# Two engines instead of one issue the mask stores of a deformable convolution: SyncE the first source rows, GpSimd the second, and the offsets' store goes ahead of the next projection's

### What is the reference?

```python
x = x + L0(_gn(x)) ;  x = x + L1(_gn(x))
# L0:
xproj  = inp @ in_w + in_b                       # projection, 512 -> 512, kept for sampling
x1     = gelu(layernorm(depthwise3x3(x)))        # over the channels of a pixel
offset = x1 @ off_w + off_b                      # 16 groups x 9 points x 2
mask   = softmax((x1 @ mask_w + mask_b), 9 points)
out    = sum over 9 points of mask * bilinear(xproj, point + offset)
out    = out @ out_w + out_b
```

### What was edited?

`store_cells` loses its loop over h and takes it as an argument. SP stores h = 0 (32 transfers per chunk), counted in `cell_out`. POOL stores h = 1 (32 per chunk), counted in `cell_last`, in its own loop: the inverse root and the clearing of `cell_acc` for chunk c, then the stores of chunk c-1. In the first image POOL waits ahead of them for the zeroing of that part of `cell_d`. The last chunk's two halves stay POOL's, behind the barrier. ACT waits for both semaphores before it copies into `cell_row`. SP stores the offsets of chunk c ahead of the projection of chunk c+1. The store of `zero_d` moves from SP to the very start of POOL, and SP waits for it before the first barrier.

```diff
-        def store_cells(eng, c, cg, out_of):
+        def store_cells(eng, c, cg, out_of, h):
             for k in range(TILES):
                 eng.wait_ge(row_ready, led(cg * TILES + (k + 1)))
-                for h in range(2):
-                    for q in range(EIGHT):
...
+                for q in range(EIGHT):
...
@@ sync
-            sp.dma_start(zero_d, zeros).then_inc(zero_out, 16)
...
+            sp.wait_ge(cell_last, 16)
             barrier(sp, 1)
...
                 store_projection(0, n * CHUNKS)
                 with sp.Fori(0, CHUNKS - 1) as c:
+                    store_offsets(c, c + n * CHUNKS)
                     store_projection(c + 1, c + (n * CHUNKS + 1))
-                    store_offsets(c, c + n * CHUNKS)
                     if n == 0:
                         sp.wait_ge(fill_out, c * (16 * FILLS) + 16 * FILLS)
                         fill(c + 1)
-                    store_cells(sp, c, c + n * CHUNKS, cell_out)
+                    store_cells(sp, c, c + n * CHUNKS, cell_out, 0)
...
                 sp.wait_ge(cell_out, led(CELLS_OUT * (n + 1) * (CHUNKS - 1)))
+                sp.wait_ge(cell_last, 16 + CELLS_OUT * (CHUNKS - 1 + n * (CHUNKS + 1)))
@@ gpsimd
             pool.memset(zeros, 0.0).then_inc(zero_ready, 1)
+            pool.wait_ge(zero_ready, 1)
+            pool.dma_start(zero_d, zeros).then_inc(cell_last, 16)
...
-                with pool.Fori(0, CHUNKS) as c:
+
+                def clear_cells(c):
                     inverse_root(var[:, :], TILES, c + (POW_IMAGE * n + 3))
                     held(pool, row_ready, led(c * TILES + n * (CHUNKS * TILES)))
                     pool.memset(cell_acc, 0.0).then_inc(cell_zero, 1)
+
+                clear_cells(0)
+                with pool.Fori(1, CHUNKS) as c:
+                    clear_cells(c)
+                    if n == 0:
+                        held(pool, fill_out, c * (16 * FILLS))
+                    store_cells(pool, c - 1, c + (n * CHUNKS - 1), cell_last, 1)
...
-                store_cells(pool, CHUNKS - 1, (n + 1) * CHUNKS - 1, cell_last)
+                for h in range(2):
+                    store_cells(pool, CHUNKS - 1, (n + 1) * CHUNKS - 1, cell_last, h)
@@ scalar
                     act.wait_ge(cell_out, led(cg * CELLS_OUT - n * CELLS_OUT))
+                    held(act, cell_last, cg * CELLS_OUT + (n * CELLS_OUT + 16))
```

More of the change, by code:

```diff
@@ L316, in conv_preact_program @@
         kept = prep[:, 112:114]
-        CELLS_OUT = 16 * TILES * 2 * EIGHT
+        CELLS_OUT = 16 * TILES * EIGHT
+        FILLS = CHUNK_PAIRS * W_PAIR // (P * 2 * C)
         def led(count):
@@ L352, in load_weights @@
                 eng.dma_start(dst, src).then_inc(w_in[slot], 16)
-        def store_cells(eng, c, cg, out_of):
+        def store_cells(eng, c, cg, out_of, h):
             for k in range(TILES):
                 eng.wait_ge(row_ready, led(cg * TILES + (k + 1)))
-                for h in range(2):
-                    for q in range(EIGHT):
[L359 to L363, removed]
+                for q in range(EIGHT):
+                    at = PLACE[k // 2] * W_PAIR + k % 2 * W_ROW + h * W_SOURCE + q * (EIGHT * TG + TG)
+                    dst = bass.AP(tensor=cell_d.tensor, offset=c * (CHUNK_PAIRS * W_PAIR) + at,
+                                  ap=[[W_EIGHT, P // EIGHT], [EIGHT * TG, WIN - 1], [1, TG]])
+                    src = cell_row[q:P - EIGHT + q + 1:EIGHT, k, :].rearrange("p (e h f) -> p e h f", e=WIN, h=2)[:, 0:WIN - 1, h]
+                    eng.dma_start(dst, src).then_inc(out_of, 16)
         PH_CELLS, PH_SAMPLE, PH_FAR, PH_OUT, PH_L1 = range(5)
@@ L415, in _ @@
                 sp.wait_ge(wp_out[k], 16 * len(range(k, GROUPS_W, 4)))
-            sp.wait_ge(zero_out, 16 * (PROWS - SIDE + 1))
+            sp.wait_ge(zero_out, 16 * (PROWS - SIDE))
+            sp.wait_ge(cell_last, 16)
             barrier(sp, 1)
@@ L424, in _ @@
                 sp.dma_start(in_b_sb[0:1, :], in_b.rearrange("(a c) -> a c", a=1)).then_inc(l0w_in, 16)
-                FILLS = CHUNK_PAIRS * W_PAIR // (P * 2 * C)
                 def fill(c):
@@ L494, in _ @@
                     feed(0, s, True, True)
-                sp.wait_ge(cell_last, CELLS_OUT * (n + 1))
+                sp.wait_ge(cell_last, 16 + CELLS_OUT * (n + 1) * (CHUNKS + 1))
                 with sp.Fori(1, PAIRS // 8 - 1) as i:
@@ L827, in _ @@
                 collect(0, 0, 0, True)
-                act.wait_ge(cell_last, CELLS_OUT * (n + 1))
+                act.wait_ge(cell_last, 16 + CELLS_OUT * (n + 1) * (CHUNKS + 1))
                 collect(1, 1, 0, False)
```

### What does the profiler show before the change?

One profiled execution on the slowest core, in us unless ns is written; L12 is line 12 of the kernel. 1 busy time (PEld: TensorE's weight loads), 2 busy tenths in 40 slices (PEclk: granted clock), 3 DMA queues, 4 the chain that ended last, 5 costly groups with the idle time before them and its releaser, 6 DMA issues. The chain is left out here.

```text
span 3403.3 us, 40606 instructions
## 1 busy us (share of the span) xinstructions
PE 2855.8 (84%) x13578; PEld 1401.8 (41%) x13578; DVE 1446.8 (43%) x1464; ACT 696.9 (20%) x818; POOL 398.4 (12%) x418
## 2 busy tenths in 40 slices
PE   3887887837999969998968887885599996999898
PEld 3633333314555524443423333332355653444343
DVE  7269788872121215200223989788231122340000
ACT  0233434320100111001013434343001101210010
POOL 0100100014000003300130010101400000140001
PEclk9898888878999989999989888887799997999999
DMA  8303433335545421100510112121645433020000
GB/s 248 111 16 98 138 96 93 93 98 165 140 110 143 109 78 59 65 12 13 121 43 13 40 52 60 52 51 49 174 105 132 126 108 111 30 81 22 16 10 31
DMA packets 225455, 281.84 MB, mean 83 GB/s; under 512 B 138044, under 2 KB 143063, under 8 KB 223641
## 3 DMA queue, kind: packets, MB, share of 16 engines
q1 hardware_dynamic: 174357, 181.98, 19.2%
q10 hardware_dynamic: 36612, 60.50, 5.9%
q0 software_dynamic: 14336, 37.24, 3.4%
HBM read 179.66 MB, written 129.28 MB: 91 GB/s over the span
## 5 line engine op out<-in xcount | busy, mean ns | idle before, releaser
L1113 PE MATMUL ps<-R 128*32 128x128 f32 x8192 | 628.8, 480 | 126.8 <-DMA R<-in_out_w 126.8
L1113 PEld LDWEIGHTS ps<-R 128*32 128x32 f32 x8192 | 406.7, 129 | 351.1 <-issue 148.8
L1178 PE MATMUL ps<-H,R 128*128 x1152 | 498.7, 593 | 0.0
L1524 DVE SCALAR_TENSOR_TENSOR R<-ps,chan_sb,R 128x512 f32<-128x512 f32 x64 | 129.0, 2214 | 704.4 <-PE ps L1090 704.4
L1074 PE MATMUL ps<-R 128*128 128x432 f32 x512 | 223.0, 601 | 141.2 <-ACT R L749 141.2
L1178 PEld LDWEIGHTS ps<-H,R 128*128 128x128 f32 x1152 | 216.4, 189 | 280.9 <-issue 280.9
L1635 DVE TENSOR_TENSOR R<-R 128x512 f32<-128x512 f32 x64 | 44.4, 696 | 602.3 <-ACT R L875 582.2
L1038 PE MATMUL ps<-H,R 128*128 (+1 forms) x576 | 255.0, 602 | 32.4 <-POOL R L575 32.4
L1172 PE MATMUL ps<-H,R 128*128 x512 | 231.4, 614 | 50.4 <-DMA R<-edge_d 28.9
L1476 DVE TENSOR_TENSOR R<-R 128x1600 f32<-128x1600 f32 x144 | 261.2, 1823 | 4.4
L1481 DVE TENSOR_TENSOR R<-R 128x1600 f32<-128x1600 f32 x144 | 261.9, 1819 | 0.5
(11 more groups left out here) (161 smaller groups left out, 2127.1 us busy)
## 6 DMA issues: line engine op xcount, KB each, us to landing
cell_d<-zero_d SPq DMA_DIRECT2D x56, 512.0 KB, 8.6
cell_d<-R SPq DMA_DIRECT2D x896, 28.0 KB, 1.8
R<-cell_d SPq DMA_DIRECT2D x396, 56.0 KB
R<-cell_d ACTq DMA_DIRECT2D x372, 56.0 KB
R<-proj_d SPq DMA_DIRECT2D x70, 256.0 KB, 4.2
H<-in_x SPq DMA_DIRECT2D x8, 2048.0 KB, 21.8
proj_d<-R SPq DMA_DIRECT2D x64, 256.0 KB
R<-in_x ACTq DMA_DIRECT2D x16, 1024.0 KB, 6.6
```

Source lines behind the costliest of these rows:

```text
L1113: ins = pe.matmul(ps[j * GC:(j + 1) * GC, pr, ct * P:(ct + 1) * P], p_ring[:, slot, g * GC:(g + 1) * GC], w_ring[pr % 2][:, :, :, t, g], s ...
L1178: ins = pe.matmul(ps[:, bank, :], w, src[:, t, bass.ds(row + ky, ROWS), kx:kx + SIDE], start=(q == 0), stop=(not border and q == len(terms ...
L1524: ins = dve.scalar_tensor_tensor(out=buf[:, o, :], in0=ps[:, 4 + o, :], scalar=chan_sb[:, o, 12:13], in1=buf[:, o, :], op0=ALU.add, op1=AL ...
```

### How fast was the old version?

| what | value |
|---|---|
| median of three runs | 3402.54 us (3400.71 to 3403.42) |
| the profiled execution | 3405.1 us, of which 3403.3 us are the span of the trace |
| mean granted TensorE clock | 0.924 of full speed |
| PE busy | 84% |
| DVE busy | 43% |
| ACT busy | 20% |
| POOL busy | 12% |
| cells stage of image 0 | from about 132 to 778 us |
| cells stage of image 1 | from about 1763 to 2410 us |

### What happened to the run time?

The kernel now needs 1.6% less time.

The changed kernel took 3348.26 us in the median of four runs (3342.85 to 3361.03), the kernel before 3402.5 (3400.71 to 3403.42). The ratio is 0.984, with a 95% interval of 0.982 to 0.986: 54 us faster, where 48.8 were forecast. The profiled execution took 3345.26 us, its span 3343.6, at a mean granted TensorE clock of 0.934.

A forecast was written before the change was run, and what follows sets the result against it. SP's issue of mask stores was taken to hold back projection and offsets, above a free period of 68.70 us. Chunks 46.5, barrier 3.5, launch -1.2 sum to 48.8 us: 3402.5 to 3353.7 us, 80% range 3346 to 3376.

The forecast's parts named there:

- What bounds the kernel: Chunk loop: SP's mask stores delay projection and offsets; moving half and reordering gains 46.5 us over both images.
- The free period: Chunk period with SP out of the way, set by DVE's sums, the gelu and PE's offset product: 68.70 us.
- The end of the stage: From the last inverse root: 4.0 us gained in image 0; barrier released by ACT instead of SP, 1.5 + 2.0 us.
- POOL's price: POOL's 32 mask stores per chunk: 0.55 us each, bounds 0.55 and 1.49, costing nothing up to 1.245.
- The rival that POOL becomes the bound: POOL's loop: stores at 1.49 us lengthen twelve periods by 7.8 us each, 94 us in all, 3448 us; chance 7%.
- DVE pays: DVE's depthwise steps slow beside POOL's stores, 1.1 us per chunk, some 15 us, 3369 us; chance 12%.
- The new order: SP's queue: offsets' store ahead of the next projection, which then waits behind the mask; claimed to cost nothing.
- both stalls should go: Chunk loop: ACT's copy waiting on the projection's store (172.7 us in all) and DVE on the offsets' store (67.7) both end.
- The rival that nothing changes: DMA engines: the stores' bytes, not their issue, hold the projection back; time stays between 3399 and 3402 us; chance 4%.
- The launch: Kernel start: `zero_d` goes ahead of the inputs PE's first real product waits for; 1.2 us lost, bounds 0 and 2.4.
- The sum: Whole kernel: 46.5 + 3.5 - 1.2 = 48.8 us gained, median 3402.5 to 3353.7 us, 1.4% faster.

The follow-up runs named there:

- the second run: The changed kernel run again, unedited, on another chip, against the kernel before: 3353.18 us in the median of five, ratio 0.984.
- The run with 37 us more: The changed kernel with 44 useless clearings of an unused buffer on POOL behind its 32 stores per trip: 3537.78 us, ratio 1.041 to the kernel before.

### Why was the prediction right, point by point?

- **What bounds the kernel.** Right. The free period was taken from one place, 68.70 us, and is 68.23 to 68.49 in both traces of the change in all but the first of the six periods of each image. The reason given for that place is not quite so: in the kernel before, SP did store masks in that period, from 274.39 to 322.53 us. What was free are the copies that it rests on (250.79 to 260.37), which lie ahead of the first mask stores; the first copy that stood for long, at 331.35 after 11.84 us, falls into the next period. The chunk of image 1 called the one with the longest held copy isn't that either: it stood 11.74 us, another one, ending at 1973.42, 12.09. Neither changes the forecast. The term was 0.3 us per period too high: image 0 gained 436.63 - 410.49 = 26.1 us (forecast 24.4), image 1 430.23 - 410.41 = 19.8 (forecast 18.0). It is the mis-sized term, 3.5 us of the 5.4 that the forecast fell short. On the chip of the second run the medians differ by 51.8 us with the same periods, so part of the 5.4 is scatter from run to run.
- **The end of the stage.** From the last inverse root to the barrier 5.8 us were gained in image 0 and 2.3 in image 1, together 8.1; the forecast had 4.0 + 1.5 + 2.0 = 7.5. The barrier is released by ACT, whose last copy ends at 744.60. `w_ring[0]` is clear at 713.59, and SP has its loads and the last offsets out at 720.68, over 20 us ahead of the barrier, as forecast.
- **POOL's price.** The bounds were 0.55 and 1.49 us. It is 0.53 beside a busy DVE, just below the lower bound. The rows of the indirect transfer were the wrong kin; why those take longer beside DVE was not tried. The trace agrees here with the Trainium skill (SBUF — State Buffer, section Who interferes with whom), which lets a two-input operation of VectorE meet GpSimd's reads and not its writing of descriptors.
- **The rival that POOL becomes the bound.** It didn't, with 22.6 us of room. The run with 37 us more shows that its price was too low: it counted twelve periods and left out the end of each stage, where the clearing of `w_ring[0]` comes as late as POOL does.
- **DVE pays.** Refuted: 10.68 us beside POOL's stores, 10.69 alone in the earlier trace rows. Beside the steps that took 11.80 stood arithmetic of POOL's (line 575, which reads SBUF) and a clearing, no issue; which of the two slowed them was not separated.
- **The new order.** Forecast as costing nothing. True once the split is there; the forecast counted it under "both stalls should go", and the run with the order alone shows that it ends DVE's stall and lengthens ACT's, by 10 us of periods in all.
- **The rival that nothing changes.** Refuted: the bytes are the same and the wait is gone. Its sentence on the Trainium skill stands as weighed (DMA: Bandwidth & Descriptors, section Issuing engines are not separate DMA queues): a second issuer only saves issue time, and here that was all that was wanted; 16 stores less, 12 us of it, were enough. For one such store the saving is 0.75 us beside 1.8 from issue to landing (median of SP's stores before); what counted is that there are 64 of them in a row.
- **The launch.** Forecast as 1.2 us lost. Ten profiles against two give 0.8 to 1.5, within their scatter of 3 us: not settled.
- **The sum.** The chunks and the ends gained 46.0 + 8.1 = 54.1 us. The profiled execution gained 59.8. The 5.7 left over lie outside the periods: 1.3 ahead of the first barrier, 0.9 in the first chunks, and the rest in stages that the change doesn't touch: 2.2 lost between the two cells stages and 5.6 gained behind the second. In the second profile, 3350.9 us with the same periods, they cancel: 3405.1 - 54.1 = 3351.0. That this agrees to 0.1 us is luck, since the launch alone varies by 2.8 us in ten profiles.

### What carries over to other kernels?

An engine that issues many small transfers is a resource like any other: add up its issue time per period, and compare the first thing behind it with the time at which that thing is due. The split pays until the queue is early, here by 3 us with a quarter of the stores moved; more brings nothing, and the receiving engine has its own room, read as the idle time ahead of its next step on the path, in its worst period (here 1.1 us with all 64 stores, where the next chunk had 4.2) and at the end of the stage too. Changing the order in this queue while it was late moved the stall instead of ending it.

### What did the runs show of the hardware?

- A store of 28 KB in 112 pieces costs SP 0.75 us of issue (0.79 in image 0 before) and POOL 0.53 to 0.55, with DVE busy or not. The queue lines of the page count 174357 packets on SP's queue before and 116869 after, for 448 stores less: 128 a store. POOL's queue goes from 14336 (14480 in the kernel with `zero_d` on POOL and the order alone) to 28816: 32 a store. The bytes are the same, 28 KB.

```profile
q1 hardware_dynamic: 116869, 168.58, 17.5%
...
q0 software_dynamic: 28816, 50.64, 5.0%
```

- In POOL's groups of stores a gap of 3.1 us stands now and then, in which POOL waits for nothing that the profile shows (the inverse root behind it at 524.32 still had 19.48 us to spare). In the chunk loops of two kernels each such gap follows on 127 or 128 of POOL's transfers: one per image with 32 stores a chunk, every second chunk with 64, none with 16 or 8. What makes it was not tried.
- The offsets' store of 864 KB landed in 10.8 us in the median before, and in 3.5 us when nothing of the projection lay ahead of it (10.6 in the kernel with the split and the old order). Behind it, a projection group took 15.95 us instead of 14.40 when SP was late.
- PE's products behind a standstill of nearly equal length (6.43 and 6.50 us) started at the same lower clock and came back to the upper one at different times, 1.5 us of the product apart.
